# A four-stage software pipeline with the steps of its iteration in another order on four engines

## The edit

All four lists have the same steps as before, in another order. On TensorE the four parts of each layer `hidden1` are spread between steps of the attention, `guard 1` comes ahead of `scores 0`, `y 4` to `y 7` come earlier against their neighbours, and the router (`x1_turned`, `logits`, `shared_gate_up`, `counts`) later. The lists of ScalarE, VectorE and GpSimd are arranged to match; the roundings of the high halves and the subtractions ahead of the flag move too. `set_up(n)` stands only in the first turn, for preparing the weights.

```diff
@@ GpSimd
 
             def iteration(a, b, c, d, more):
+                at(d, a2_low, 0)
                 at(b, inverse_std, 0)
-                at(d, a2_low, 0)
+                at(d, a2_low, 1)
                 at(b, x1_low)
                 at(b, masked_weights)
-                at(d, a2_low, 1)
                 at(d, a3_low, 0)
                 at(d, a3_low, 1)
                 at(b, first_low)
+                at(d, inverse_std, 3)
                 at(b, routed)
-                at(d, inverse_std, 3)
                 at(d, centre)
                 at(d, scale)
                 at(c, x3_low)
                 at(b, inverse_std, 1)
                 at(b, x2_low)
+                at(c, a1_low, 0)
                 at(b, x2_bias)
                 at(b, key_map)
                 at(b, query_map)
-                at(c, a1_low, 0)
                 at(c, a1_low, 1)
                 at(c, a1_low, 2)
...
@@ TensorE
 
             def iteration(a, b, c, d, more, low=False):
+                at(d, hidden1, 0, 0, low)
                 at(b, weigh, 6, 0)
                 at(b, weigh, 6, 1)
-                at(d, hidden1, 0, 0, low)
+                at(d, hidden1, 0, 1, low)
+                at(a, v_piece, 0)
+                at(d, hidden1, 0, 2, low)
                 at(a, y, 0)
                 at(b, weigh, 7, 0)
+                at(d, hidden1, 0, 3, low)
+                at(a, v_piece, 1)
+                at(a, guard, 0)
                 at(b, weigh, 7, 1)
-                at(d, hidden1, 0, 1, low)
-                at(d, hidden1, 0, 2, low)
-                at(d, hidden1, 0, 3, low)
-                at(a, v_piece, 0)
-                at(a, v_piece, 1)
                 at(d, hidden1, 1, 0, low)
                 at(d, hidden1, 1, 1, low)
+                at(a, y, 1)
+                at(d, hidden1, 1, 2, low)
                 at(a, v_piece, 2)
                 at(a, v_piece, 3)
-                at(d, hidden1, 1, 2, low)
-                at(a, guard, 0)
+                at(d, hidden1, 1, 3, low)
                 at(a, v_piece, 4)
-                at(b, x1_turned)
                 at(a, v_piece, 5)
-                at(d, hidden1, 1, 3, low)
-                at(a, y, 1)
-                at(b, logits)
                 at(a, v_piece, 6)
+                at(a, guard, 1)
                 at(a, scores, 0)
-                at(a, guard, 1)
                 at(a, minus_max, 0, 0)
                 at(a, minus_max, 0, 1)
+                at(a, y, 2)
+                at(a, v_piece, 7)
+                at(b, x1_turned)
                 at(d, warm, NB - 2, 6)
                 at(d, hidden2, 0, 0, low)
-                at(a, y, 2)
-                at(a, v_piece, 7)
-                at(d, hidden2, 0, 1, low)
                 at(a, scores, 1)
                 at(a, guard, 2)
                 at(a, minus_max, 1, 0)
-                at(b, shared_gate_up, 0)
                 at(a, minus_max, 1, 1)
-                at(b, shared_gate_up, 1)
+                at(d, hidden2, 0, 1, low)
                 at(a, y, 3)
                 at(d, hidden2, 0, 2, low)
+                at(b, logits)
                 at(d, hidden2, 0, 3, low)
                 at(a, weigh, 0, 0)
                 at(a, scores, 2)
                 at(a, guard, 3)
+                at(a, weigh, 0, 1)
                 at(a, minus_max, 2, 0)
-                at(a, weigh, 0, 1)
                 at(a, minus_max, 2, 1)
-                at(b, counts)
+                at(a, y, 4)
                 at(d, hidden2, 1, 0, low)
                 at(d, hidden2, 1, 1, low)
                 at(d, hidden2, 1, 2, low)
                 at(d, hidden2, 1, 3, low)
-                at(a, y, 4)
+                at(b, shared_gate_up, 0)
+                at(b, shared_gate_up, 1)
+                at(a, scores, 3)
+                at(a, guard, 4)
                 at(a, weigh, 1, 0)
                 at(a, weigh, 1, 1)
-                at(a, scores, 3)
-                at(a, guard, 4)
+                at(b, counts)
+                at(a, minus_max, 3, 0)
+                at(a, minus_max, 3, 1)
+                at(a, y, 5)
                 at(d, warm, NB - 3, 10)
                 at(d, last_layer, 0, low)
-                at(a, minus_max, 3, 0)
                 at(d, last_layer, 1, low)
-                at(a, minus_max, 3, 1)
-                at(a, y, 5)
+                at(a, weigh, 2, 0)
                 at(d, ffn_turned)
                 at(d, warm, NB - 3, 10)
-                at(a, weigh, 2, 0)
                 at(a, weigh, 2, 1)
+                at(b, shared_down)
                 at(a, guard, 5)
                 at(a, scores, 4)
-                at(a, minus_max, 4, 0)
                 at(c, x3_turned)
                 at(c, warm, NB - 2, 8)
-                at(b, shared_down)
+                at(a, minus_max, 4, 0)
                 at(a, minus_max, 4, 1)
                 at(b, routed)
                 at(a, y, 6)
                 at(a, weigh, 3, 0)
+                at(c, ffn_gate_up, 0, low)
                 at(a, weigh, 3, 1)
-                at(c, ffn_gate_up, 0, low)
                 at(a, guard, 6)
                 at(a, scores, 5)
                 at(a, minus_max, 5, 0)
                 at(a, minus_max, 5, 1)
                 at(b, warm, NB - 1, 8)
                 at(b, x2_turned)
+                at(a, y, 7)
+                at(c, ffn_gate_up, 1, low)
                 at(a, weigh, 4, 0)
-                at(c, ffn_gate_up, 1, low)
-                at(a, y, 7)
                 at(b, warm, NB - 1, 5)
                 at(b, keys_values, 0)
                 at(b, keys_values, 1)
                 at(b, warm, NB - 1, 8)
+                at(a, scores, 6)
                 at(a, guard, 7)
-                at(a, scores, 6)
                 at(b, key_value_sums)
                 at(b, warm, NB - 1, 5)
-                at(a, minus_max, 6, 0)
                 at(a, weigh, 5, 0)
                 at(b, linear_values)
+                at(a, minus_max, 6, 0)
+                at(a, minus_max, 6, 1)
+                at(a, weigh, 5, 1)
                 at(c, ffn_gate_up, 3, low)
                 at(c, warm, NB - 2, 6)
-                at(a, minus_max, 6, 1)
-                at(a, weigh, 5, 1)
                 at(b, o1_turned)
                 at(a, scores, 7)
                 at(a, minus_max, 7, 0)
...
@@ ScalarE
 
             def iteration(a, b, c, d, more, set_up=None):
+                at(a, y_high, 0)
                 at(d, gelu1, 0)
-                at(a, y_high, 0)
                 at(a, v_copy, 0)
+                at(d, a2_high, 0)
                 if set_up is not None:
                     set_up(0)
+                if set_up is not None:
+                    set_up(1)
                 at(a, v_copy, 1)
-                at(d, a2_high, 0)
+                at(a, y_high, 1)
                 at(a, v_copy, 2)
-                if set_up is not None:
-                    set_up(1)
+                at(a, v_copy, 3)
                 if set_up is not None:
                     set_up(2)
-                at(a, v_copy, 3)
+                at(d, gelu1, 1)
                 at(a, v_copy, 4)
-                at(b, x1_high)
+                if set_up is not None:
+                    set_up(3)
                 at(a, v_copy, 5)
-                at(a, y_high, 1)
-                at(d, gelu1, 1)
+                at(d, a2_high, 1)
                 at(a, exponential, 0, 0)
                 at(a, exponential, 0, 1)
                 at(a, y_high, 2)
-                at(b, router_exp)
                 at(a, v_copy, 6)
-                at(d, a2_high, 1)
                 at(a, v_copy, 7)
+                at(b, x1_high)
                 at(a, exponential, 1, 0)
-                if set_up is not None:
-                    set_up(3)
-                at(b, shared_tanh)
                 at(a, exponential, 1, 1)
                 at(a, y_high, 3)
+                if set_up is not None:
+                    set_up(4)
+                if set_up is not None:
+                    set_up(5)
                 at(d, gelu2, 0)
                 at(d, a3_high_alone, 0)
                 if set_up is not None:
-                    set_up(4)
-                if set_up is not None:
-                    set_up(5)
+                    set_up(6)
+                at(b, router_exp)
+                if set_up is not None:
+                    set_up(7)
                 at(a, exponential, 2, 0)
                 at(a, exponential, 2, 1)
+                at(a, y_high, 4)
                 at(d, gelu2, 1)
                 at(d, a3_high_alone, 1)
+                at(b, shared_tanh)
                 at(d, a3_high, 0)
-                if set_up is not None:
-                    set_up(6)
-                at(a, y_high, 4)
-                if set_up is not None:
-                    set_up(7)
+                at(b, first_high)
+                at(d, a3_high, 1)
                 if set_up is not None:
                     set_up(8)
+                at(a, exponential, 3, 0)
```

(243 more changed lines are left out.)

## What the kernel has to compute

```python
x = L0_attn_x                                    # (32, 256, 128)
x = _layernorm(x + attn(x, Q, K, VO))            # softmax(xQ (xK)^T / sqrt(128)) x VO, 16 heads
x = _layernorm(x + moe(x))                       # top 8 of 64 experts, capacity 64, and a shared expert
x = _layernorm(x + linear_attn(x))               # elu + 1 features, Wout, bout
h = silu(lin(x, w1)) * lin(x, w2)                # 128 -> 512
h = gelu(lin(h, h1)); h = gelu(lin(h, h2))       # 512 -> 512
x = _layernorm(x + lin(h, w3))                   # 512 -> 128
...
pos = jnp.cumsum(onehot, axis=0)[jnp.arange(N), flat_e] - 1
valid = pos < C                                  # tokens behind an expert's 64th place are dropped
```

## The kernel as it stood

| | value |
|---|---|
| median of three runs | 2182.87 us |
| the profiled execution, its span | 2181.71 us, 2179.9 us |
| granted TensorE clock, mean | 0.997 |
| TensorE busy | 2118.4 us, 97% |
| VectorE, ScalarE, GpSimd busy | 68%, 67%, 34% |
| chain that ended last | PE 88%, DVE 4%, issue 4%, ACT 3% |

### Profiler output for the unedited kernel

The page is one execution under the profiler, slowest core; times in us unless marked ns, Lnnn a source line. Parts: engine busy times, 40 slices in busy tenths (PEclk is TensorE's granted clock), DMA queues, the critical chain, the costliest instruction groups (busy, mean ns, idle before and its releaser), DMA issues.

```text
span 2179.9 us, 58946 instructions
## 1 busy us (share of the span) xinstructions
PE 2118.4 (97%) x19017; PEld 1957.1 (90%) x19017; DVE 1488.8 (68%) x4978; ACT 1454.6 (67%) x3038; POOL 749.2 (34%) x1024
## 2 busy tenths in 40 slices
PE   7899999999999999999999999999999999999987
PEld 6798999989999999999999999999999999999976
DVE  6677767767666666666766667666766666666654
ACT  5464667576777777666666676767777766777744
POOL 3141524334333333333333333333333333333331
PEclk9999999999999999999999999999999999999999
DMA  3140403223000000000000000000000000000000
GB/s 111 51 126 29 144 29 109 73 66 99 22 22 20 20 22 22 22 22 22 22 22 22 22 22 22 22 22 22 20 11 19 22 22 22 22 22 20 18 21 6
DMA packets 70418, 79.75 MB, mean 37 GB/s; under 512 B 7665, under 2 KB 67793, under 8 KB 70225
## 3 DMA queue, kind: packets, MB, share of 16 engines
q1 hardware_dynamic: 61008, 65.29, 10.1%
q10 hardware_dynamic: 9216, 12.59, 1.9%
HBM read 73.65 MB, written 4.19 MB: 36 GB/s over the span
## 4 chain that ended last, share of the span: by engine, by line
PE 88%; DVE 4%; issue 4%; ACT 3%; DMA 0%; ACTq 0%; POOL 0%; SPq 0%; DVEq 0%; POOLq 0%
PE OO L659 21%; PE S L618 8%; PE S L627 6%; PE F L858 5%; PE F L861 5%; PE M L714 4%; PE Y L602 4%; PE Y L564 3%; PE Y L566 3%; PE Y L565 3%; PE S L564 3%; PE S L566 2%; PE S L565 2%; PE OO L564 2%; PE OO L566 2%
## 5 line engine op out<-in xcount | busy, mean ns | idle before, releaser
L659 PE MATMUL OO<-V,Ex 128*128 128x129 f32 x4096 | 524.9, 278 | 7.8 <-issue 5.5
L659 PEld LDWEIGHTS OO<-V,Ex 128*128 128x128 f32 x4096 | 487.9, 192 | 11.8 <-issue 8.4
L1072 ACT ACTIVATE Ex<-S 128x512 f32<-128x512 f32 x512 | 298.0, 595 | 200.3 <-PE S L627 196.6
L1400 DVE SCALAR_TENSOR_TENSOR acc<-OO,rden,acc 128x128 f32<-128x128 f32 x960 | 281.7, 344 | 9.4 <-DVE rden L1389 0.3
L1383 DVE TENSOR_REDUCE negm<-Y 128x2 bf16<-128x512 f32 x256 | 176.7, 690 | 162.1 <-PE G L602 156.9
L431 POOL TENSOR_TENSOR a2l<-FF,a2h 128x512 fp32r<-128x512 f32 x120 | 153.0, 1288 | 306.3 <-ACT a2h L1235 258.4
L1377 DVE TENSOR_TENSOR yl<-Y,yh 128x512 fp32r<-128x512 f32 x256 | 175.4, 685 | 118.7 <-ACT yh L1059 118.5
L1059 ACT ACTIVATE yh<-Y 128x512 fp32r<-128x512 f32 x256 | 152.9, 597 | 55.4 <-PE Y L566 32.1
L627 PE MATMUL S<-ident_bf,negm 128*128 128x128 bf16 x2048 | 184.9, 221 | 0.0
L1214 ACT ACT_TABLE_LOAD x90 | 115.5, 1283 | 90.4 <-issue 89.3
L1383 DVE TENSOR_REDUCE negm<-G 128x2 bf16<-128x512 f32 x256 | 174.2, 681 | 0.1
(11 more groups left out here) (302 smaller groups left out, 6034.7 us busy)
## 6 DMA issues: line engine op xcount, KB each, us to landing
wgu_in<-in_wgu SPq DMA_DIRECT2D x240, 192.0 KB, 2.5
wd_in<-in_wd ACTq DMA_DIRECT2D x64, 192.0 KB, 2.4
xT_in<-in_xT SPq DMA_DIRECT2D x32, 128.0 KB, 2.0
x_res<-in_x SPq DMA_DIRECT2D x32, 128.0 KB, 2.1
out<-yout SPq DMA_DIRECT2D x32, 128.0 KB, 1.8
stage_in<-in_h SPq DMA_DIRECT2D x8, 256.0 KB, 3.1
FF<-in_qk SPq DMA_DIRECT2D x4, 256.0 KB, 4.7
stage_in<-in_vo SPq DMA_DIRECT2D x4, 256.0 KB, 6.3
```

The lines of the kernel that those rows point to most:

```text
L659: ins = mm(O[j][:, tc * T:tc * T + D + 1], Ex[:, p % 2, j, c:c + P], V[:, uc, h, :], start=(uc == 0), stop=(uc == TC - 1))
L1072: act_do(Ex[:, p % 2, j, :], S[j][:], ACT.Exp, scale=SCALE).then_inc(ex_sb.sem, 1)
L1400: v.scalar_tensor_tensor(out=acc[:, tc, :], in0=O[j][:, tc * T:tc * T + D], scalar=rden[:, j, tc:tc + 1], in1=(x_res if h == 0 else acc)[: ...
```

## Expected

The prediction took TensorE to bound the kernel and summed 2183 - 7.5 (guard wait) - 4.5 (changes of kind) + 4 (drain) = 2175 us, range 2160 to 2191.

## On the chip

Change in run time: +0.85%.

The kernel after the change takes 2201.14 us, the median of four runs (2200.48 to 2202.63), against 2182.84 us before. The ratio is 1.0085, with a 95% interval of 1.0072 to 1.0097: slower by 18.3 us, where 7.8 us less was forecast.

The account below looks back on a forecast made before the run.

Parts of the forecast that it names:

- TensorE bounds the kernel, and only its gaps can change: TensorE, 99.5% busy between 1400 and 2000 us: the change removes no work, so only its gaps can shrink.
- The one wait, taken for that of guard 1: Head pair 1's score-maximum product waits for y's low half; five value pieces ahead remove it: 32 x 0.23 = 7.5 us.
- Fewer and cheaper changes of kind: TensorE switching between kinds of product: 54 changes a turn become 52, saving 0.14 us a turn, 4.5 us in all.
- The drain: Last 100 us: router logits and exponential queue among an older batch's FFN steps, two chains partly serial, about +4 us.
- The way named for slower: Scores 0 waits 0.6 us a turn for the copy of value piece 5, giving 2199 us; slower had chance 0.22.

## Review

### Why the prediction was wrong

The main cause of the slowdown is one VectorE instruction that became longer beside a GpSimd one. In the new order, the 16-element tensor_scalar that ends the head sums of the linear attention comes just behind the start of a GpSimd subtraction, in nearly every turn, and takes 0.80 us where it took 0.23 us (medians of 32). A TensorE product waits for it, and the products around it start 0.47 us further apart than in the same order with that instruction rewritten. The sum of the prediction took each VectorE instruction at its old length; that an order can change the length of an instruction was the step left out. With this instruction alone written as a tensor_tensor with one input in PSUM, and every step left in the new order, the kernel took 2187.93 us in place of 2201.14 us: 13.2 us of the 18.3 us, and 0.48 us of the 0.69 us that a turn had grown.

- **TensorE bounds the kernel, and only its gaps can change.** This held. It was busy 2119.3 us against 2118.4 us, and the 19.9 us that the profiled span grew are idle time and stretched steps between its products.
- **The one wait, taken for that of guard 1, would vanish for 7.5 us.** This step failed. The wait was that of the next pair's guard, behind scores 1: it ends a chain from the product with the first maximum through a table load of 1.28 us, two exponentials, a rounding and a subtraction, 3.72 us from the table load to the guard both before and after the change. The value pieces set ahead of guard 1 do nothing for it. From 700 to 2000 us it stayed at 5.0 us in 22 waits, where it was 5.4 us in 23, and a wait of scores 1 for the exponentials, 5.5 us in 22 waits, came to it, as work had been taken out of this stretch. With the head sums rewritten and two parts of hidden2 set as cover there, both waits went and the kernel took 2175.09 us, 8.3 us less than the kernel before on the same chip, where with the head sums alone it took 5.1 us more. With one part moved alone, and the tensor_scalar left, it took 2202.67 us: the wait moved on to the next y.
- **Fewer and cheaper changes of kind, 0.14 us a turn.** Not settled. The two slow steps into the last layer are gone, 0.20 and 0.23 us became 0.12 us each. In the run at 2175.09 us a turn takes 56.61 us against 56.84 us before the change; the guard's wait of 0.23 us is gone from it, and an idle time of 0.24 us ahead of the y of pair 6 has come (5.4 us in 23 waits). By recorded idle time the two cancel, which would leave 0.23 us for changes of kind and the rest; but what a wait costs can be twice its recorded idle time, as at the head sums, so this is no measurement of the term.
- **The drain would cost 4 us.** It missed in sign: from the transposes of one late batch's FFN output to the last such transposes, 160.8 us after against 163.2 us before. The last 100 us hold 21.15 us without TensorE work, where they held 21.75 us.
- **The way named for slower, a wait of scores 0 for a copy of a value piece, at 2199 us.** Its time came within about 2 us, but not its mechanism: no such wait is among TensorE's after the change. That agreement is luck.

Of the 0.69 us that a turn grew, 0.48 us are the tensor_scalar, shown by rewriting it alone. The 0.21 us left are about the new wait of scores 1, 0.25 us of idle time a turn; this is a fit and not a test, since in the run that took this wait away the old wait of the guard went with it. The two together gave another 0.44 us a turn (57.05 to 56.61 us), and the guard's part of that was lost in the kernel before as well.

Two things stay open. The part ahead of the steady turns ran to 652.9 us where it was 647.0 us before; with the one instruction rewritten it was 645.5 us, with hidden2 moved too 650.7 us, and no run tells what decides it. Each of these is from one traced execution. And the idle time of 0.24 us a turn ahead of the seventh pair's y gave no gain when it was taken away: with x3 normalized earlier it went, but the kernel took 2176.86 us, and a product behind it, the first of the next FFN, then waited for GpSimd's low half of x3 and came no earlier than without the move. What that half waits for was not tried.

### What to carry to other kernels

Before a reordering is priced, list the VectorE instructions that feed TensorE and see which GpSimd instructions they would run beside: a small one that is slowed by a neighbour can cost more than the reordering was to gain (here 13.2 us against a forecast of 7.8 us). Follow a wait to the pair and step that it belongs to before counting it as saved, and price the whole chain behind it against the work that stands in the stretch; here a filler moved within the stretch saved nothing, and one brought in from outside did. In the runs here a wait that was taken away was worth only what the next product behind it could use.

### What the hardware showed unexpectedly

The length of a VectorE instruction depended on 0.1 us of order against GpSimd: 0.23 us when it came just ahead of a subtraction, 0.80 us when just behind its start, and 0.17 us as a tensor_tensor with one input in PSUM beside the same subtraction. The normalization of x1, two tensor_scalars a turn, shows the like: their shortest, median and longest time in ns before the change, then the same after it with one pair of them beside GpSimd's subtraction of that moment:

```profile
L1420 DVE TENSOR_SCALAR x<-acc,mv,rstd x64: 334/340/1292, 74.5 to 2102.8; 128x128 f32<-128x128 f32 x64
```

```profile
L1420 DVE TENSOR_SCALAR x<-acc,mv,rstd x64: 334/342/822, 83.9 to 2125.7; 128x128 f32<-128x128 f32 x64
...
1206.63 1.28 POOL L431 TENSOR_TENSOR a2l<-FF,a2h 128x512 fp32r<-128x512 f32 x1 [2.82 <-ACT a2h L1224]
1207.17 1.08 DVE L1420 TENSOR_SCALAR x<-acc,mv,rstd 128x128 f32<-128x128 f32 x2
```

The two take 1.08 us together here, beside a subtraction that runs from 1206.63 to 1207.91 us, where the median of one is 0.34 us. In all, the 64 of them took 33.1 us after the change and 20.0 us before. In the kernel that took 2175.09 us they also took 33.1 us, and none of TensorE's waits from 700 to 2000 us is for them in either kernel: a VectorE instruction that lengthens costs time where TensorE waits for it. The Trainium skill, page "SBUF — State Buffer", section "Who interferes with whom", says that an instruction with at most one SBUF input and outside the two-port modes does not contend with GpSimd; the 0.17 us of the rewritten instruction agree.
